# A two-layer graph kernel: order of the last batch, its closing sums, and who writes two small operands

## The edit

The last batch takes its blocks by row pairs (both head groups of pair 0, then of pair 1, ...), so that tails 0 and 1 of it run in its own round, and REST has tails 2 and 3. The loads of the second head group and of its v move to the round's first steps. The sums of the batch before move to the steps 23 to 37.

In REST the sums are made in parts: each of eight sums has a place in PSUM of its own; six of them take the message tiles 0 to 3 early, 4 and 5 later, and 6 and 7 at the end; two are made whole at the end. VectorE adds a sum from PSUM straight to the result, where before ScalarE copied it and GpSimd added it.

In all rounds ScalarE writes the messages' high half from PSUM (before, VectorE wrote it from ScalarE's copy), and GpSimd makes the negative mean (before, VectorE).

```diff
-def block_of(k):
-    return k % BLOCKS // QB, k % QB
+def block_of(k, by_rows):
+    k = k % BLOCKS
+    return (k % KC, k // KC) if by_rows else (k // QB, k % QB)
...
+OWN_SECOND = QB + 1
+TAIL_LAST = {1: TAIL[1], 2: TAIL[2], 3: TAIL[3], 0: (39, 46, 49, 51), OWN_SECOND: (43, 50, 53, 55)}
+SUMS_LAST = 23, 25, 27, 29, 31, 33, 35, 37
...
-TAIL_ALONE = (None, (1, 8, 9, 10), (2, 11, 12, 13), (5, 14, 15, 16))
-SUMS_ALONE = tuple(range(17, 25))
+TAIL_ALONE = {2: (1, 8, 10, 11), 3: (5, 12, 13, 14)}
+SUMS_ALONE = tuple(range(15, 23))
+
+PARTIAL_SUMS = (4, range(0, 3), range(0, 4)), (6, range(3, 6), range(0, 4)), (12, range(0, 6), range(4, 6))
...
+LOAD_SECOND_LAST = 1, 1, 2, 2, 3, 3, 4, 4
+LOAD_V_LAST = 1, 10
...
+        sum_banks = (s_ps[:, 0, 0:512], s_ps[:, 0, 512:1024], s_ps[:, 1, 0:512], s_ps[:, 1, 512:1024], t_ps[:, 1, :],
+                     o_ps, side_ps, t_ps[:, 0, :])
...
-        last = Plan(prev=True, own=True, front=False, flip=1)
+        last = Plan(prev=True, own=True, front=False, tail_steps=TAIL_LAST, sums=SUMS_LAST, flip=1,
+                    tails=[1, 2, 3, 0, OWN_SECOND], by_rows=True)
...
+            def partial_sum(r, i, tiles):
+                if tiles[0] == 0 and i == 0:
+                    pe.wait_ge(*r.count("masked", 0))
+                elif tiles[0] == 0 and i == 5:
+                    pe.wait_ge(*r.count("o32", 0))
+                elif tiles[0] == 0 and i >= 6:
+                    pe.wait_ge(*r.count("m32", r.plan.messages(NT - 1 - (i == 6))))
+                for j in tiles:
+                    if tiles[0] and i == 0:
+                        pe.wait_ge(*r.count("msghi", r.plan.messages(j)))
+                        pe.wait_ge(*r.count("msglo", r.plan.messages(j)))
+                    for part in range(2):
+                        mm = pe.matmul(sum_banks[i][:, 0:D], adj_t[:, j, P * i:P * i + P], msg16[:, j, part, :],
+                                       start=(j + part == 0), stop=(j == NT - 1 and part == 1))
+                if tiles[-1] == NT - 1:
+                    mm.then_inc(r.sems["side"], 1)
...
                 for i in r.plan.piece_at(s, "a"):
-                    neighbour_sums(r, i)
+                    if r.plan.own:
+                        neighbour_sums(r, i)
+                    else:
+                        partial_sum(r, i, range(0 if i >= 6 else 6, NT))
+                for at, sums, tiles in PARTIAL_SUMS:
+                    if r is REST and at == s:
+                        for i in sums:
+                            partial_sum(r, i, tiles)
...
-                nc.scalar.activation(m32[:, use % 2, 0:D], bank[:, 0:D], ACT.Copy, scale=deg_scaled[:, tile:tile + 1])
+                nc.scalar.copy(msg16[:, tile % NT, 0, :], bank[:, D:2 * D]).then_inc(r.sems["msghi"], 1)
+                nc.scalar.activation(m32[:, use % 2, 0:D], bank[:, 0:D], ACT.Copy, scale=deg_scaled[:, tile % NT:tile % NT + 1])
                 nc.scalar.copy(m32[:, use % 2, D:2 * D], bank[:, D:2 * D]).then_inc(r.sems["m32"], 1)
...
-            def negative_mean(r, order):
-                at = slice(2 * order, 2 * order + 2)
-                dve.wait_ge(*r.count("rstd", order + 1))
-                nc.vector.scalar_tensor_tensor(out=neg_mean[:, at], in0=mean_var[:, at, 0], scalar=-1.0,
-                                               in1=rstd[:, at], op0=ALU.mult, op1=ALU.mult).then_inc(r.sems["negmean"], 1)
...
+            def last_result(r, i):
+                dve.wait_ge(*r.count("side", r.plan.fill("a", i)))
+                if i == 0:
+                    dve.wait_ge(*r.count("base", r.plan.messages(NT - 1)))
+                nc.vector.scalar_tensor_tensor(out=base[:, i, :], in0=sum_banks[i][:, 0:D], scalar=1.0 / W_SCALE,
+                                               in1=base[:, i, :], op0=ALU.mult, op1=ALU.add).then_inc(r.sems["result"], 1)
...
-            def message_hi(r, tile):
-                dve.wait_ge(*r.count("m32", r.plan.messages(tile)))
-                copy = m32[:, r.plan.copies.index(("m", tile)) % 2, :]
-                nc.vector.tensor_copy(msg16[:, tile, 0, :], copy[:, D:2 * D]).then_inc(r.sems["msghi"], 1)
...
                 nc.gpsimd.tensor_tensor(rstd[:, at], var_eps[:, at], minus_half[:, :], ALU.pow).then_inc(r.sems["rstd"], 1)
+                pool.wait_ge(*r.count("rstd", order + 1))
+                for i in range(2 * order, 2 * order + 2):
+                    op = nc.gpsimd.tensor_scalar(neg_mean[:, i:i + 1], mean_var[:, i, 0:1], -1.0, rstd[:, i:i + 1], ALU.mult,
+                                                 ALU.mult)
+                op.then_inc(r.sems["negmean"], 1)
```

More of the change, by code:

```diff
@@ L114, with __init__ @@
 LOAD_V = 1, 21
+LOAD_SECOND_LAST = 1, 1, 2, 2, 3, 3, 4, 4
+LOAD_V_LAST = 1, 10
 LOAD_V_LATE = 6, 21
 class Plan:
-    def __init__(self, prev, own, front, front_steps=FRONT, tail_steps=TAIL, sums=SUMS, last_pv=PV, steps=UNITS, flip=0,
+    def __init__(self, prev, own, front, front_steps=FRONT, tail_steps=TAIL, sums=SUMS, last_pv=PV, steps=UNITS, flip=0, tails=None, by_rows=False,
                  kinds="qkv", second=()):
@@ L130, in __init__ @@
         self.relus, self.split = ((-4, -3), -2) if own else ((-4, -4), -3)
-        self.tails = [1, 2, 3] * prev + [0] * own
+        self.by_rows = by_rows
+        self.tails = tails or [1, 2, 3] * prev + [0] * own
         fronts = range(4) if front else ()
@@ L147, in __init__ @@
         assert len({p[0] for p in pieces}) == len(pieces) and self.pieces[-1][0] < steps - 2
-        self.copies = [p[1:] for p in self.pieces if p[1] in "mav"]
+        self.copies = [p[1:] for p in self.pieces if p[1] in ("mav" if own else "mv")]
         self.projections = [p[1:] for p in self.pieces if p[1] in "qkfs"]
@@ L217, in totals @@
         if self.prev:
-            out |= {"sum32": NT, "result": NT, "stored0": 16, "stored1": 16, "stored": 32}
+            out |= {"result": NT} if not self.own else {"sum32": NT, "result": NT}
+            out |= {"stored0": 16, "stored1": 16, "stored": 32}
         if self.own:
@@ L246, in __init__, with unit, block_of, first_block @@
                 self.base[name] = earlier.base[name] + self.before.totals().get(name, 0)
+    def unit(self, u):
+        return unit_of(u, (self.plan if u >= 0 else self.before).by_rows)
+    def block_of(self, k):
+        return block_of(k, (self.plan if k >= 0 else self.before).by_rows)
+    def first_block(self, g):
+        return [k for k in range(BLOCKS) if self.block_of(k)[0] == g][0]
+    def heads_done(self, m):
+        own = m % QB == 0 or m >= QB
+        last = [k for k in (range(BLOCKS) if own else range(-BLOCKS, 0)) if self.block_of(k)[1] == m % QB][-1]
+        return last + 1
     def known(self, name, n):
@@ L420, in x1_of @@
         def x1_of(m):
-            return base[:, 2 * m:2 * m + 2, :]
+            return base[:, 2 * (m % QB):2 * (m % QB) + 2, :]
         def rows_of_qk(eng, batch, g, done, which, rows, nodes=slice(0, N)):
@@ L447, in o_lo @@
         def o_lo(eng, r, k):
-            g, qb = block_of(k)
+            g, qb = r.block_of(k)
             at = slice(2 * P * qb, 2 * P * qb + 2 * P)
@@ L460, in message_lo @@
             eng.wait_ge(*r.count("msghi", r.plan.messages(tile)))
-            eng.tensor_tensor(msg16[:, tile, 1, :], copy[:, D:2 * D], msg16[:, tile, 0, :],
+            eng.wait_ge(*r.count("m32", r.plan.messages(tile)))
+            eng.tensor_tensor(msg16[:, tile % NT, 1, :], copy[:, D:2 * D], msg16[:, tile % NT, 0, :],
                               ALU.subtract).then_inc(r.sems["msglo"], 1)
@@ L467, in add_own_bias @@
             eng.wait_ge(*r.count("relu", order + 1))
-            eng.tensor_tensor(base[:, tile, :], base[:, tile, :], own_bias[:, :], ALU.add).then_inc(r.sems["self"], 1)
+            eng.tensor_tensor(base[:, tile % NT, :], base[:, tile % NT, :], own_bias[:, :], ALU.add).then_inc(r.sems["self"], 1)
         def own_terms(eng, r, tile):
@@ L473, in own_terms @@
             eng.wait_ge(*r.count("self", i))
-            eng.tensor_tensor(base[:, tile, :], base[:, tile, :], copied(r.plan, "m", tile)[:, 0:D],
+            eng.tensor_tensor(base[:, tile % NT, :], base[:, tile % NT, :], copied(r.plan, "m", tile)[:, 0:D],
                               ALU.add).then_inc(r.sems["base"], 1)
@@ L501, in side_bank @@
         def side_bank(plan, kind, index):
-            return side_ps if plan.own or plan.fill(kind, index) % 2 == 0 else s_ps[:, 1, 512:1024]
+            if plan.own:
+                return side_ps
+            if not plan.prev:
+                return s_ps[:, 1, 512:1024] if plan.fill(kind, index) % 2 else side_ps
+            return side_ps if plan.fill(kind, index) % 2 else t_ps[:, 0, :]
+        sum_banks = (s_ps[:, 0, 0:512], s_ps[:, 0, 512:1024], s_ps[:, 1, 0:512], s_ps[:, 1, 512:1024], t_ps[:, 1, :],
+                     o_ps, side_ps, t_ps[:, 0, :])
         x_t = x.rearrange("b (t p) c -> b p t c", p=P)
@@ L522, in gnn_kernel @@
```

(58 more changed lines are left out.)

6 lines of the change are left out of this document (3 added, 3 removed).

## The computation

```python
h = relu(layernorm(x))
q, k, v = h @ Wq.T + bq, h @ Wk.T + bk, h @ Wv.T + bv
scores = q k^T / sqrt(32), -inf where adj == 0       # 8 heads
x = x + softmax(scores) @ v @ Wo.T + bo
h = relu(layernorm(x))
mi, mj = h @ W[:, :256].T, h @ W[:, 256:].T
x = x + deg * (mi + b) + adj @ mj                    # deg: row sums of adj
```

## Where the time went without the edit

| | |
|---|---|
| median of 3 runs (lowest to highest) | 1362.36 us (1359.62 to 1365.11) |
| profiled execution, its own time | 1361.55 us |
| its span in the profile | 1359.7 us |
| TensorE (PE) busy | 1257.3 us, 92% |
| VectorE (DVE) busy | 1176.4 us, 87% |
| ScalarE (ACT) busy | 1126.0 us, 83% |
| GpSimd (POOL) busy | 865.2 us, 64% |

### One profiled run, no edit

The page is one execution under the profiler, slowest core; times in us unless marked ns, Lnnn a source line. Parts: engine busy times, 40 slices in busy tenths (PEclk is TensorE's granted clock), DMA queues, the critical chain, the costliest instruction groups (busy, mean ns, idle before and its releaser), DMA issues.

```text
span 1359.7 us, 33921 instructions
## 1 busy us (share of the span) xinstructions
PE 1257.3 (92%) x11846; PEld 857.4 (63%) x11846; DVE 1176.4 (87%) x2825; ACT 1126.0 (83%) x2171; POOL 865.2 (64%) x1212
## 2 busy tenths in 40 slices
PE   3689998999999998999989999899999999899987
PEld 2456755677557775577656776567755776566654
DVE  6699899898998889988899888988899888888873
ACT  4598888988898888988879888988879888798863
POOL 5656667765686666766667666766658656664562
PEclk9799999999999999999999999999999999999998
DMA  8596655666566755666566665666656676653331
GB/s 254 151 174 145 156 130 130 137 149 153 126 136 133 160 148 120 142 125 164 125 133 132 149 156 124 139 144 148 145 125 131 131 169 131 129 117 75 75 71 47
DMA packets 467081, 184.53 MB, mean 136 GB/s; under 512 B 361568, under 2 KB 456160, under 8 KB 466912
## 3 DMA queue, kind: packets, MB, share of 16 engines
q1 hardware_dynamic: 466336, 181.31, 59.5%
q10 hardware_dynamic: 576, 1.05, 0.4%
HBM read 64.82 MB, written 33.55 MB: 72 GB/s over the span
## 4 chain that ended last, share of the span: by engine, by line
PE 66%; DVE 10%; issue 9%; ACT 6%; DMA 4%; POOL 3%; SPq 1%; DVEq 0%; POOLq 0%; ACTq 0%
PE t_ps L738 18%; PE s_ps L727 12%; PE o_ps L760 10%; PE side_ps L890 8%; PE side_ps L810 4%; PE side_ps L869 4%; PE side_ps L841 3%; DVE probs L1156 3%; PE o_ps L766 2%; ACT probs L951 2%; DVE probs L1174 2%; DMA h_t<-h 2%; PE side_ps L856 2%; DVE probs_t L1165 1%; ACT probs_t L959 1%
## 5 line engine op out<-in xcount | busy, mean ns | idle before, releaser
L1156 DVE CUSTOM_DVE_ANT_0 probs<-s_ps,mask_add 128x1024 f32<-128x1024 f32 x504 | 614.9, 1220 | 117.2 <-PE s_ps L727 112.9
L951 ACT ACTIVATE probs<-probs,neg_max 128x1024 f32<-128x1024 f32 x504 | 581.0, 1153 | 110.0 <-DVE neg_max L1156 107.0
L1348 POOL TENSOR_TENSOR probs<-probs 128x256 f16<-128x256 f32 x504 | 348.8, 692 | 383.4 <-DVE probs L1174 383.4
L738 PE MATMUL t_ps<-ident,probs 128*128 128x128 f32 x3024 | 425.9, 275 | 43.5 <-ACT probs_t L959 28.1
L738 PEld LDWEIGHTS t_ps<-ident,probs 128*128 128x128 f32 x3024 | 352.3, 141 | 180.1 <-issue 71.7
L959 ACT COPY probs_t<-t_ps 128x512 f32<-128x512 f32 x512 | 295.7, 578 | 48.4 <-PE t_ps L738 40.7
L727 PE MATMUL s_ps<-k_op,q_op 128*128 128x512 f16 x1024 | 308.0, 383 | 6.7 <-DMA k_op<-qk_next 6.7
L1165 DVE COPY probs_t<-t_ps 128x256 f32<-128x256 f32 x512 | 211.0, 412 | 1.5 <-PE t_ps L738 1.4
L760 PE MATMUL o_ps<-probs_t,v_op 128*32 128x256 f32 x3072 | 206.9, 387 | 4.9 <-DVE o L1187 4.9
L1174 DVE CAST probs<-probs 128x256 f16<-128x256 f32 x504 | 175.4, 348 | 1.2 <-ACT probs L951 1.2
L727 PEld LDWEIGHTS s_ps<-k_op,q_op 128*128 128x128 f16 x1024 | 87.2, 98 | 93.6 <-DVE neg_max L1156 40.3
(11 more groups left out here) (96 smaller groups left out, 1379.3 us busy)
## 6 DMA issues: line engine op xcount, KB each, us to landing
x_in<-in_x SPq DMA_DIRECT2D x62, 256.0 KB, 3.0
probs_t<-probs SPq DMA_TRANSPOSE x512, 2.4
qk_other<-qk SPq DMA_DIRECT2D x32, 256.0 KB, 2.6
out<-base SPq DMA_DIRECT2D x32, 256.0 KB, 2.4
v_next<-m SPq DMA_DIRECT2D x24, 256.0 KB, 2.5
v_op<-v_next SPq DMA_DIRECT2D x16, 384.0 KB, 3.6
qk_next<-qk SPq DMA_DIRECT2D x24, 256.0 KB, 2.5
q_op<-qk_next SPq DMA_DIRECT2D x20, 256.0 KB, 4.1
```

Source lines behind the costliest of these rows:

```text
L738: mm = pe.transpose(t_ps[:, half, P * j:P * j + P], probs_of(u)[:, P * k:P * k + P], ident32[:, :])
L951: nc.scalar.activation(at, at, ACT.Exp, bias=neg_max[:, u:u + 1], scale=-1.0, accum_out=row_sum[:, u:u + 1]).then_inc(r.sems["exp"], 1)
L1156: nc.vector.tensor_tensor_reduce(out=probs_of(u), in0=s_ps[:, u % 2, :], in1=mask_add[:, 2 * qb + qt, :], scale=-1.0, scalar=3e38, op0=ALU ...
L1348: nc.gpsimd.tensor_tensor(probs16[:, u % 4, 1, :], probs_of(u)[:, KT * P:N], probs16[:, u % 4, 0, :], ALU.subtract).then_inc(r.sems["plo"], 1)
```

## Measured

Faster: a run takes 1.1% less time than it did.

| | before | after |
|---|---|---|
| median | 1360.99 us (4 runs, 1359.61 to 1365.11) | 1346.41 us (4 runs, 1343.61 to 1348.81) |
| ratio | | 0.9889, 95% interval 0.9871 to 0.9907 |
| profiled execution, its own time | 1361.55 us | 1343.61 us |
| its span | 1359.7 us | 1341.8 us |

The time fell by 14.6 us (1360.99 less 1346.41). The spans of the profiled executions lie 17.9 us apart (1359.7 less 1341.8), because the one of after is its fastest. Of its four executions two took 1344 us and two 1348.5 to 1348.8; what was longer in the latter is not known, as no trace of them was kept.

A forecast was written before the change was run, and what follows sets the result against it. TensorE was taken to bound the kernel through the last batch, followed by about 53 us in which engines wait for one another. 16 us saved less 4 given back made 12 us: 1350 us, range 1343 to 1357.

The forecast's parts named there:

- the stretch behind the last batch: About 53 us after the last batch in which engines wait for one another; 16 us to be saved there.
- 4 us given back: The costs set against the 16 us saved, leaving 12 us.
- The earlier start of the last tail: Behind the last batch: the last tail runs at once from 1319.5, h_t lands near 1331, 5 us earlier.
- the messages at full clock: Last two messages, behind the last batch: TensorE has other work meanwhile, so nearer full clock, 2 us saved.
- the sums' shorter end: Behind the last messages: four matmuls in each of six sums and two whole sums, 6.1 us, 8 us saved.
- the way out through VectorE alone: The closing sum's way out, at the kernel's end: 1 us saved.
- copy, addition and store: Behind the eight closing sums in the kernel before: taken to last 5.7 us.
- the tail at 1 to 4 us: Last batch: one more output product and two more messages, 3 x 1.3 us of TensorE, partly hidden, 1 to 4 us given back.
- the loads at about 1 us: Last batch: the earlier loads of the second head group may cost a microsecond.
- the discount: Last batch: stretches where VectorE sets the pace hide some of the tail's 3 x 1.3 us, leaving 1 to 4 us.
- ScalarE's copy of the high half: Additional ScalarE copy of 0.36 us for each of 64 tiles, 23 us of work; 0 to 3 us given back.
- The rival of 1375 us: ScalarE's 23 us land mostly in TensorE's wait, last batch stalls 6 us on loads: 1375 us; slower had chance 0.04.

The follow-up runs named there:

- one own tail: The changed kernel with the last batch's second own tail moved back behind the last batch, sums in parts kept; 1348.77 us, ratio 0.9915 to the kernel before.

## Looking back

### Why the prediction was right, and where it was wrong

The forecast was 1350 us, between 1343 and 1357; measured were 1346.4. The direction was right, and the size came out near in part by luck, because the sum was made up of the wrong parts: 16 us from the stretch behind the last batch less 4 us given back. The measured 14.6 us come about 8 from the changes in all rounds and about 6 from the last batch's new order.

**The main cause.** There are two gains of similar size. With the two all-round changes alone (ScalarE writes the messages' high half, GpSimd makes the negative mean) the kernel took 1352.4 us beside 1360.6: 8.2 us. Within it the negative mean is what counts: with it alone back on VectorE the changed kernel's time was 0.9928 of the kernel before's instead of 0.9889, about 5 us more. The other part of the gain, some 6 us by the ratios (3 to 10 by their intervals), is the new end of the last batch: against the kernel with the all-round changes alone, the stretch behind the last batch's scores went from 51.3 to 36.5 us and the last round from 149.4 to 157.2 us.

**The stretch behind the last batch: 16 us forecast, 16.0 in the traces (52.5 to 36.5).** The mechanism was right and the total exact, its terms less so. (The all-round changes alone gave 1.2 of the 16.0 us. And one tail newly left this stretch, not two: the first one ran in its own round before as well. The price of one tail, which the prediction gave back, fits that.) The earlier start of the last tail was put at 5 us and measured 5.9; the messages at full clock at 2 and measured 2.7; the sums' shorter end at 8 and measured 6.5, because TensorE now waits for the last message's two halves, a wait that whole sums had hidden (the parts that need them start 1.7 us behind the last message's end); the way out through VectorE alone was put at 1 and measured 0.9. The prediction took 5.7 us for copy, addition and store before; that stretch holds the eighth sum too, and from the last sum to the end it was 4.0. With the sums made whole again and everything else kept this stretch took 44.1 us and the time was 1352.8 us; with the second tail put back into it, it took 46.5 and the time was 1348.8.

**The last round: the tail at 1 to 4 us and the loads at about 1 us forecast, 7.9 us in all measured (149.4 to 157.2 us, against the kernel with the all-round changes alone).** These are the terms that were mis-sized. The tail was priced as one output product and two messages of 1.3 us on TensorE, 3.9 us, less a discount for stretches where VectorE sets the pace. Its matmuls do take 3.9 us, but nothing was hidden: with the tail taken out again the round was 6.9 us shorter, of which 5.5 arose where the tail runs and 1.4 before it. The step that failed is the discount, and the price left out 1.6 us more of waiting (before its transposes TensorE stood idle 8.1 us in the last round with this tail and 6.5 without).

The loads of the second head group make TensorE wait 3.5 us once, at the round's ninth unit, and over the next 5 us the granted clock was 0.66 in the mean. With the tail taken out the wait was 3.0 us and the clock stayed at 1.00; there the round was 2.0 us behind the old order by its twelfth unit and 0.9 us at its end (150.3 and 149.4). So the loads, with the new order of the first units, cost 2.0 us, and 1.4 more with the longer wait and the clock; the remaining pieces, moved sums among them, give 1 us back. Later loads, or other work at that place, were not tried.

**ScalarE's copy of the high half: 0 to 3 us given back forecast, nothing left in the time.** The term held in the middle rounds, 0.4 us a round or 2.3 us in six. But it has a gain in the stretch at the end, where the halves of a message are on the path: 1.7 us. With the high half put back on VectorE the kernel took 1344.3 us, the change as made 1346.4, intervals of the ratios overlapping. Although 64 copies of 0.36 us are 23 us of ScalarE's work, TensorE's wait for ScalarE's copies grew by 5.7 us over the kernel.

**The negative mean: not priced at all.** This is the step that is missing from the sum, and its largest omission, about 5 us. What the operation cost was the place in order where it stood: once a round VectorE had to wait 0.6 us there for GpSimd's power, the operation behind it took 0.62 us instead of its usual 0.15, and VectorE's copy for TensorE came 1.2 us later. A kernel in which VectorE only waits at that place, and GpSimd does the operation, took 0.9928 of the kernel before too; its shortest middle rounds took 159.6 us against 158.9 without the wait and 160.1 with the operation as well, so the wait is some 0.7 of the 1.2 us. On top of this the granted clock fell behind this wait in two of the six middle rounds of the kernel before, 2.2 of the 6.5 us by which those were longer. The Trainium skill, "PSUM — Partial Sum Buffer", section "Engine vs sequencer instructions", states that the queues of ScalarE, VectorE and GpSimd are strictly first in, first out. The traces agree: nothing of VectorE overtakes the wait, and TensorE's wait for VectorE's copy, 5.9 us in four middle rounds with the negative mean on VectorE, is 1.0 us without.

**The rival of 1375 us** needed ScalarE's 23 us of added copies to land mostly in TensorE's waits, and a stall of 6 us on the loads; that stall was 3.5 us. In four middle rounds TensorE's wait for ScalarE's copies grew from 11.8 to 14.5 us only, and its wait for VectorE's fell from 5.9 to 1.0.

### What to carry to other kernels

Price a small operation that moves between engines by the wait that stands before it in its engine's order and by what stands behind it there, not by its duration: here a wait with no work behind it brought back 0.7 of the 1.2 us that the operation and its wait cost a round. In a final stretch where engines wait for one another, move everything that doesn't need the last result ahead of it; that shortens the path and gives TensorE work that keeps its clock (1.00 for the last messages with sums in parts, 0.61 with whole ones). A piece moved out of such a stretch into a round that TensorE bounds is paid there in full and more (5.5 us for 3.9 us of matmuls), and loads pulled ahead for it can cost a wait and the clock behind it; here 10.0 us were won and 6.9 paid.

### What the runs showed of the hardware

A wait of a few microseconds was enough for TensorE's granted clock to fall in some rounds of otherwise equal ones. Where VectorE waited for GpSimd's power, TensorE stood still 0.7 to 1.2 us and, after a short piece of work, 1.1 us again; behind that the clock fell in seven of 18 middle rounds (two of six in the kernel before, three with the negative mean alone put back, two with the wait alone), which took 1.0 to 1.3 us more than their like. In the 18 middle rounds of the kernel after, of the all-round changes alone and of the high half put back, it fell in none.

It fell elsewhere too, in one middle round each of two kernels, behind waits of 2.2 and 2.3 us for a turned h. With whole sums at the end, five of the six middle rounds took 158.9 to 159.2 us and one 162.7. In that round TensorE waited 2.3 us for a turned h (0.8 us in the same round after), and the six matmuls of a message behind it took 2.61 us, twice their 1.31 at 2.4 GHz, which is 1.2 GHz:

```profile
1015.60 2.61 PE L917 MATMUL side_ps<-w,h_t 128*128 128x512 f16 x6 [2.30 <-DMA h_t<-h]
```

The stretch of ten microseconds around it and that of these six matmuls:

```profile
1010.22:1020.22 10.00, 7.70 (x62) 4.15 (x64) 6.65 (x15) 7.98 (x17) 6.83 (x10) 0.83 0.91 157
1015.60:1018.21 2.61, 2.61 (x7) 1.02 (x8) 0.60 (x2) 0.63 (x2) 2.27 (x4) 0.53 0.86 174
```

The Trainium skill, "TensorE: Matmul & The Clock Gate", section "What's actually happening", states that a gate sets the array's clock by how busy it has been of late; these rows agree. The length of one wait alone does not tell whether the clock falls: in the last round it fell behind a wait of 3.5 us in the kernel after and one of 2.1 with the negative mean put back, and not behind one of 3.0 with one own tail. The longer wait and the fall together cost this round 3.8 us (162.7 less 158.9), as much as some of the effects measured here; why h came late there is not known. Comparing rounds of the same work by their length in the trace told apart what the medians alone could not.

GpSimd takes 0.27 us for a negative mean of one column, twice per norm, where VectorE took 0.15 us for both columns. In the middle rounds that costs nothing that the runs show: GpSimd is busy 67% of the span.
